# Value-output weight products of layers 1 to 5 made ahead of the layers and passed through DRAM

**Profiler page.** The page is one execution under the profiler, slowest core; times in us unless marked ns, Lnnn a source line. Parts: engine busy times, 40 slices in busy tenths (PEclk is TensorE's granted clock), DMA queues, the critical chain, the costliest instruction groups (busy, mean ns, idle before and its releaser), DMA issues.

```text
span 839.2 us, 16114 instructions; the slowest of 8 cores (829.6 to 839.2 us)
## 1 busy us (share of the span) xinstructions
PE 742.5 (88%) x5727; PEld 527.2 (63%) x5728; DVE 587.1 (70%) x1011; ACT 626.4 (75%) x1184; POOL 440.7 (53%) x274
## 2 busy tenths in 40 slices
PE   6266699995596879999999999999999999999985
PEld 2133466652463357777777777777777777777864
DVE  1699521116684977888888888888888888888442
ACT  4667474544534569888998898998898998989863
POOL 0877102121575776666655667555766566665310
PEclk9589789999599899999999999999999999999997
DMA  8920000000000001100030003001300010000000
GB/s 223 302 83 0 0 1 1 0 1 0 0 2 0 0 2 53 57 2 1 28 108 2 2 28 109 2 1 29 107 2 2 1 29 1 2 2 2 1 2 16
DMA packets 9489, 25.19 MB, mean 30 GB/s; under 512 B 2860, under 2 KB 5452, under 8 KB 8292
## 3 DMA queue, kind: packets, MB, share of 16 engines
q1 hardware_dynamic: 9412, 24.18, 9.0%
HBM read 23.85 MB, written 0.33 MB: 29 GB/s over the span
## 4 chain that ended last, share of the span: by engine, by line
PE 72%; DVE 10%; issue 7%; POOL 6%; ACT 5%; DMA 0%; SPq 0%; DVEq 0%; POOLq 0%; ACTq 0%
PE banks L1260 12%; PE banks L1030 12%; PE banks L1175 7%; PE banks L1241 7%; PE banks L1125 6%; PE banks L1321 5%; PE banks L481 4%; PE banks L467 4%; DVE h L376 3%; PE banks L1226 3%; PE banks L1352 2%; PE banks L129 2%; POOL conv_acc L801 2%; PE banks L851 1%; POOL qk_rot L1090 1%
## 5 line engine op out<-in xcount | busy, mean ns | idle before, releaser
L1210 POOL TENSOR_TENSOR prob<-prob,row_inv 128x1024 f32<-128x1024 f32 x30 | 57.1, 1903 | 169.9 <-DVE row_inv L1205 169.9
L1083 POOL TENSOR_TENSOR qk_rot<-qk_rot,rot_b 128x1024 f32<-128x1024 f32 x60 | 142.1, 2368 | 4.1 <-DVE rot_b L1077 4.1
L1030 PE MATMUL banks<-w_qk,x_a 128*128 128x512 f32 x240 | 124.1, 620 | 6.2 <-DVE x_b L1413 3.1
L1090 POOL TENSOR_TENSOR qk_rot<-qk_rot,rnorm 128x1024 f32<-128x1024 f32 x60 | 114.2, 1904 | 28.5 <-ACT rnorm L1054 28.5
L1260 PE MATMUL banks<-y_t,w_vo 128*128 128x128 f32 x960 | 128.1, 278 | 0.5 <-ACT y_t L971 0.5
L1260 PEld LDWEIGHTS banks<-y_t,w_vo 128*128 128x128 f32 x960 | 118.0, 192 | 15.5 <-issue 13.1
L1076 DVE TENSOR_TENSOR qk_rot<-banks,rot 128x512 f32<-128x512 f32 x120 | 83.0, 691 | 25.5 <-ACT qk_sq L1036 22.3
L1036 ACT ACTIVATE qk_sq<-banks 128x512 f32<-128x512 f32 x120 | 71.6, 597 | 27.5 <-PE banks L1030 24.0
L1077 DVE TENSOR_TENSOR rot_b<-banks,rot 128x512 f32<-128x512 f32 x120 | 81.7, 681 | 0.0
L1326 ACT ACT_TABLE_LOAD x60 | 77.0, 1283 | 1.1
L1125 PE MATMUL banks<-ident,qk_rot 128*128 128x128 f32 x480 | 73.7, 278 | 4.1 <-issue 2.1
(11 more groups left out here) (186 smaller groups left out, 1447.6 us busy)
## 6 DMA issues: line engine op xcount, KB each, us to landing
w_qk<-in_w_qk SPq DMA_DIRECT2D x6, 1024.0 KB, 8.5
wv_t<-in_wv_t SPq DMA_DIRECT2D x6, 512.0 KB, 3.6
w_o<-in_w_o SPq DMA_DIRECT2D x6, 512.0 KB, 4.5
w_up<-in_w_up SPq DMA_DIRECT2D x1, 2048.0 KB
w_dn<-in_w_dn SPq DMA_DIRECT2D x1, 2048.0 KB
w<-in_w SPq DMA_DIRECT2D x6, 341.0 KB, 3.0
w<-in_w SPq DMA_DIRECT2D x6, 192.0 KB, 3.0
pick<-in_pick SPq DMA_DIRECT2D x1, 768.0 KB, 7.2
```

The costliest lines, as they stand in the source:

```text
L1030: nc.tensor.matmul(bank[j % 2][:, :], x_a[:, blk(n)], w_qk[:, layer % 2, j * BANK:(j + 1) * BANK], start=True, stop=True).then_inc(S["proj ...
L1083: nc.gpsimd.tensor_tensor(both, both, rot_b[:, side * INNER:(side + 1) * INNER], ALU.add).then_inc(S["rope%d" % side], 1)
L1090: nc.gpsimd.tensor_tensor(heads, heads, rnorm[:, u, side * HEADS:(side + 1) * HEADS].unsqueeze(2).broadcast_to([P, HEADS, DH]), ALU.mult). ...
```

**Old kernel.**

| what | before |
|---|---|
| time of the profiled execution | 841.35 us |
| its span, slowest core (0) | 839.2 us |
| spans of the other seven cores | 829.6 to 834.9 us |
| median of cores 0 to 3, of cores 4 to 7 | 832.3, 831.2 us |
| busy of the span: PE, ACT, DVE, POOL | 742.5 (88%), 626.4 (75%), 587.1 (70%), 440.7 us (53%) |
| mean granted TensorE clock, core 0 | 0.947 |
| HBM read, written | 23.85 MB, 0.33 MB |

**Task.**

```python
def l2norm(t): return t / jnp.maximum(jnp.linalg.norm(t, axis=-1, keepdims=True), 1e-12)

def attn_layer(x, Wqkv, qs, ksc, Wo):            # 16 heads of 64, D = 128, windows of 32
    q, k, v = (sh(t) for t in jnp.split(x @ Wqkv, 3, -1))
    q = l2norm(q) * qs
    k = l2norm(k) * ksc
    q = q * cos * scale + rotate_half(q) * sin * scale
    k = k * cos * inv + rotate_half(k) * sin * inv
    out = local_attention(q, k, v)               # masked softmax over this window and the one before
    return out.transpose(0, 2, 1, 3).reshape(b, n, INNER) @ Wo

def ffn_layer(x, g, bln, W1, b1, W2, b2):
    xn = (x - mu) / jnp.sqrt(var + 1e-05) * g + bln
    a, gate = jnp.split(xn @ W1 + b1, 2, -1)
    return a * jax.nn.gelu(gate, approximate=False) @ W2 + b2

x = x + layernorm(ssm(layernorm(x)))             # selective scan, 16 states
x = x + layernorm(moe(layernorm(x)))             # 8 experts, top 2, 512 hidden
x = x + layernorm(dynamic_conv(layernorm(x)))    # 16 heads, 31 taps, softmax over the taps
y = layernorm(x)
for i in range(6):
    y = attn_layer(shift_tokens(y), Wqkv[i], q_scale[i], k_scale[i], Wo[i]) + y
    y = ffn_layer(shift_tokens(y), ln_g[i], ln_b[i], W1[i], b1[i], W2[i], b2[i]) + y
x = x + layernorm(y)                             # x is (4, 1024, 128) f32
```

**Modification.** The steps `vo` and `vo_keep` leave the layers' lists; the other steps keep their order. The twelve parts are numbered 0 to 11 (layer 0 first). Parts 0 and 1 stay in the SSM stage. Parts 2, 3, 4, 5, 10 and 11 are made in the six norm passes between the stages, behind the averages on TensorE and behind the Exps on ScalarE, and parts 6 to 9 in the convolution's front. Parts 0 to 3 (layers 0 and 1) go straight to the two slots of `w_vo`. Parts 4 to 11 go to a buffer `vo_out`, from there to DRAM (`vo_mem`, an internal tensor), and are loaded as layers 2 to 5 in turn, each when the layer two before has made its last output. The weight loads are split by parts, and their buffer's half is filled again as soon as its part is multiplied. The MoE's first matmul waits until part 3 is copied, and the layers start when all twelve parts are.

```diff
@@ -109,7 +109,7 @@
     k.norm_outs = k.norm_links = 0
-def norm_pass(nc, k, chunks, src, dst, res=None, ready=None):
+def norm_pass(nc, k, chunks, src, dst, res=None, ready=None, vo=None):
@@ -132,6 +132,9 @@
             pe.wait_ge(N["n_sq"], base + c + 1)
             nc.tensor.matmul(variance(c)[:, 0:n], k.mean[:, :], k.nsq[:, at:at + n], start=True,
                              stop=True).then_inc(N["n_var"], 1)
+        if vo:
+            pe.wait_ge(k.L["vo_kept"], vo)
+            layer_vo(nc, k, pe, vo, 6)
     def scalar(act):
         if ready:
@@ -147,6 +150,8 @@
             nc.scalar.activation(rstd, variance(c)[:, 0:n], ACT.Ln, bias=k.eps[:, 0:1]).then_inc(N["n_log"], 1)
             act.wait_ge(N["n_log"], base + c + 1)
             nc.scalar.activation(rstd, rstd, ACT.Exp, scale=-0.5).then_inc(N["n_rstd"], 1)
+        if vo:
+            layer_vo_keep(nc, k, act, vo, 6)
     def vector(dve):
         for c, (at, n) in enumerate(chunks):
@@ -260,7 +265,9 @@
-            layer_vo(nc, k, pe, 0, part, 2)
+            if part == 1:
+                pe.wait_ge(k.L["vo_kept"], 1)
+            layer_vo(nc, k, pe, part, 2)
@@ -453,6 +460,7 @@
+        pe.wait_ge(k.L["vo_kept"], 4)
@@ -665,6 +674,11 @@
+    def vo_front(pe, n):
+
+        pe.wait_ge(k.L["vo_kept"], n - 1)
+        layer_vo(nc, k, pe, n, 4 + 2 * (n % 2))
+
@@ -679,8 +693,13 @@
             need(pe, S["v_sub"], b - 1)
             nc.tensor.matmul(bank[b % 2][:, 0:LIVE], x_a[:, blk(b)], w_lin[:, :], start=True,
                              stop=True).then_inc(S["v_log_mm"], 1)
+            if b in (1, 2):
+                vo_front(pe, VO_CONV + b - 1)
+        vo_front(pe, VO_CONV + 2)
+        vo_front(pe, VO_CONV + 3)
         for j in range(2 * CONV[0][1]):
             turn(pe, j)
+        pe.wait_ge(k.L["vo_kept"], VO_CONV + 4)
         for c in range(2):
             n = CONV[c][1] * P
             at = slice(CONV[c][0] * P, sum(CONV[c]) * P)
@@ -718,13 +737,20 @@
             act.wait_ge(S["v_tr"], 2 * b + half + 1)
             nc.scalar.activation(turned_to(b, half), turned_from(half), ACT.Copy).then_inc(S["v_wt%d" % half], 1)
+        def vo_keep(n):
+            layer_vo_keep(nc, k, act, n, 4 + 2 * (n % 2))
+
         exps(0)
         part_of(0, 0, w, "v_norm", "v_hi")
+        vo_keep(VO_CONV + 0)
         exps(1)
+        vo_keep(VO_CONV + 1)
         part_of(0, 1, w_rest, "v_r1", "v_mid")
+        vo_keep(VO_CONV + 2)
         part_of(0, 2, w_rest, "v_r2", "v_lo")
-        for b in blocks(0):
-            turned(b, 0)
+        vo_keep(VO_CONV + 3)
+        turned(0, 0)
+        turned(1, 0)
         part_of(1, 0, w, "v_norm", "v_hi")
         part_of(1, 1, w_rest, "v_r1", "v_mid")
         part_of(1, 2, w_rest, "v_r2", "v_lo")
@@ -809,17 +835,24 @@
+    k.w_vo = k.sb("w_vo", [P, 2, HEADS, D])
+    k.vo_out = k.sb("vo_out", [P, 2, 2, HP // 2, D])
 ...
-    k.w_vo = k.sb("w_vo", [P, 2, HEADS, D])
 ...
-    k.L = k.sems("""const_loaded qk_loaded0 qk_loaded1 vo_loaded vo_kept scale_loaded0 scale_loaded1 ffn_loaded0
-        ffn_loaded1 vo_done projected rot_ready xa_ready""")
+    k.L = k.sems("""const_loaded qk_loaded0 qk_loaded1 vo_loaded0 vo_loaded1 vo_kept scale_loaded0 scale_loaded1 ffn_loaded0
+        ffn_loaded1 vo_done vo_stored0 vo_stored1 w_vo_loaded0 w_vo_loaded1 out_done projected rot_ready xa_ready""")
+
+
+VO_PARTS = 2 * DEPTH
+SPILLED = 2 * 2
+
+
@@ -833,33 +866,57 @@
         load_ffn(sp, k, dram, layer)
-def load_vo(sp, k, dram, layer):
-    at = slice(layer * P, (layer + 1) * P)
-    sp.dma_start(k.wv_t[:, :, :], dram["wv_t"][at, :, :]).then_inc(k.L["vo_loaded"], 16)
-    sp.dma_start(k.w_o[:, :, :], dram["w_o"][at, :, :]).then_inc(k.L["vo_loaded"], 16)
-
-
-def layer_vo(nc, k, pe, layer, part, first):
-
-    pe.wait_ge(k.L["vo_loaded"], 32 * (layer + 1))
-
-    need(pe, k.L["vo_kept"], 2 * layer + part)
-
-    for i in range(4):
+def load_vo(sp, k, dram, n):
+    layer, part = divmod(n, 2)
+    at, heads = slice(layer * P, (layer + 1) * P), slice(4 * part, 4 * part + 4)
+    sp.dma_start(k.wv_t[:, heads, :], dram["wv_t"][at, heads, :]).then_inc(k.L["vo_loaded%d" % part], 16)
+    sp.dma_start(k.w_o[:, heads, :], dram["w_o"][at, heads, :]).then_inc(k.L["vo_loaded%d" % part], 16)
+
+
+def layer_vo(nc, k, pe, n, first, heads=range(4)):
+
+    part = n % 2
+    pe.wait_ge(k.L["vo_loaded%d" % part], 32 * (n // 2 + 1))
+    for i in heads:
         for half in range(2):
             r, hp = 64 * half, 4 * part + i
             ins = nc.tensor.matmul(k.bank[first + half][:, i * D:(i + 1) * D], k.wv_t[r:r + 64, hp, :],
                                    k.w_o[r:r + 64, hp, :], start=True, stop=True)
-    ins.then_inc(k.L["vo_done"], 1)
-
-
-def layer_vo_keep(nc, k, act, layer, part, first):
-    act.wait_ge(k.L["vo_done"], 2 * layer + part + 1)
+    if heads[-1] == 3:
+        ins.then_inc(k.L["vo_done"], 1)
+
+
+def layer_vo_keep(nc, k, act, n, first):
+
+    layer, part = divmod(n, 2)
+    act.wait_ge(k.L["vo_done"], n + 1)
+    if n >= SPILLED + 2:
+        act.wait_ge(k.L["vo_stored%d" % part], 16 * (layer - SPILLED // 2))
     for half in range(2):
         head = HP * half + 4 * part
-        ins = nc.scalar.activation(k.w_vo[:, layer % 2, head:head + 4, :],
-                                   k.bank[first + half][:, :].rearrange("p (h d) -> p h d", h=4), ACT.Copy)
+        to = k.vo_out[:, part, half, :, :] if n >= SPILLED else k.w_vo[:, layer, head:head + 4, :]
+        ins = nc.scalar.activation(to, k.bank[first + half][:, :].rearrange("p (h d) -> p h d", h=4), ACT.Copy)
     ins.then_inc(k.L["vo_kept"], 1)
+
+
+def vo_spill(sp, k, dram):
+
+    for n in range(2, VO_PARTS):
+        if n + 2 < VO_PARTS:
+            sp.wait_ge(k.L["vo_done"], n + 1)
+            load_vo(sp, k, dram, n + 2)
+        if n >= SPILLED:
+            layer, part = divmod(n, 2)
+            sp.wait_ge(k.L["vo_kept"], n + 1)
+            to = dram["vo_mem"][layer * P:(layer + 1) * P, :, :].rearrange("p (a h) d -> p a h d", a=2)
+            sp.dma_start(to[:, :, 4 * part:4 * part + 4, :], k.vo_out[:, part, :, :, :]).then_inc(k.L["vo_stored%d" % part], 16)
+    for part in range(2):
+        sp.wait_ge(k.L["vo_stored%d" % part], 16 * (VO_PARTS - SPILLED) // 2)
+
+
+def load_w_vo(sp, k, dram, layer):
+    at = slice(layer * P, (layer + 1) * P)
+    sp.dma_start(k.w_vo[:, layer % 2, :, :], dram["vo_mem"][at, :, :]).then_inc(k.L["w_vo_loaded%d" % (layer % 2)], 16)
 def load_qk(sp, k, dram, layer):
@@ -883,15 +940,17 @@
 def layers_load_rest(sp, k, dram):
     L = k.L
-    sp.wait_ge(L["vo_done"], 2)
-    load_vo(sp, k, dram, 1)
+    for n in range(2):
+        sp.wait_ge(L["vo_done"], n + 1)
+        load_vo(sp, k, dram, n + 2)
+    vo_spill(sp, k, dram)
     for layer in range(DEPTH - 2):
-        sp.wait_ge(L["vo_done"], 2 * (layer + 2))
-        load_vo(sp, k, dram, layer + 2)
         sp.wait_ge(L["rot_ready"], layer + 1)
         load_scale(sp, k, dram, layer + 2)
         sp.wait_ge(L["projected"], 4 * NBLK * (layer + 1))
         load_qk(sp, k, dram, layer + 2)
+        sp.wait_ge(L["out_done"], NBLK * (layer + 1))
+        load_w_vo(sp, k, dram, layer + 2)
         sp.wait_ge(L["xa_ready"], NBLK * (layer + 1))
         load_ffn(sp, k, dram, layer + 2)
@@ -975,30 +1034,6 @@
-    def vo_at(g):
-
-
-        layer, part = g // NBLK + 1, g % NBLK - 3
-        return (layer, part) if part >= 0 and layer < DEPTH else None
-
-    def vo_until(g):
-
-        return 2 + sum(vo_at(i) is not None for i in range(g + 1))
-
-    def vo(pe, g, n, u):
-
-        if vo_at(g) is not None:
-
-            done(pe, g, "crossed3")
-            layer_vo(nc, k, pe, *vo_at(g), 0)
-
-    def vo_keep(act, g, n, u):
-        if vo_at(g) is not None:
-            layer, part = vo_at(g)
-
-            done(act, (layer - 1) * NBLK - 1, "out_done")
-            layer_vo_keep(nc, k, act, layer, part, 0)
-
@@ -1021,7 +1056,6 @@
-            need(pe, S["vo_kept"], vo_until(g - 1))
@@ -1254,7 +1288,10 @@
         layer = g // NBLK
         if part == 0:
             done(pe, g, "y_kept00 y_kept01 y_kept10 y_kept11")
-            pe.wait_ge(S["vo_kept"], 2 * (layer + 1))
+            if layer < 2:
+                pe.wait_ge(S["vo_kept"], 2 * (layer + 1))
+            else:
+                pe.wait_ge(S["w_vo_loaded%d" % (layer % 2)], 16 * (layer // 2))
         for i in range(4 * part, 4 * part + 4):
             hp, r = divmod(i, 2)
             ins = nc.tensor.matmul(out_bank(u, 6)[:, 0:BLK], w_vo[:, layer % 2, HP * r + hp, :], y_t[:, i, :],
@@ -1368,17 +1405,16 @@
         "tensor": [(attend, 4, 0), (heads_turn, 2, 0), (f_up, 5, "f_gates"), (heads_turn, 2, 1), (attend, 4, 1),
-                   (f_up, 5, "f_values"), (vo, 1), (score, 3, 1), (out, 4, 0), (f_down, 5), (out, 4, 1), (project, 0, 0),
+                   (f_up, 5, "f_values"), (score, 3, 1), (out, 4, 0), (f_down, 5), (out, 4, 1), (project, 0, 0),
```

(36 more changed lines are left out.)

**Predicted.** TensorE was taken to set the pace in the layers, and ScalarE's copies in chains to hurt elsewhere. The terms -10.8 + 1.2 + 0.6 + 2.2 + 1.0 gave -5.8 us; forecast 837.5 us, range 832 to 842.

**Effect.** Run time went down by 0.61%.

The changed kernel took 834.34 us (median of 18 runs) beside 841.98 us of the kernel before in the same comparison; the ratio is 0.9939, with a 95% interval from 0.9917 to 0.9961. The way to it was another one than forecast.

What follows compares the result with a forecast made beforehand.

Steps and rivals of the forecast that it cites:

- Each of the ten gives 1.08 us, 10.8 us in all: Layers 1 to 5, where TensorE sets the pace: removing ten products at about 1.08 us each takes off 10.8 us.
- The DRAM traffic has whole layers to hide in: Trip of the products through DRAM: claimed to hide behind whole layers, with no term of its own in the sum.
- 1.2 us for the first norms of the pairs, 0.6 us at the router: Norm passes: ScalarE's copies cost 0.4 us in each of three first norms; the router's matmul waits 0.6 us for copies.
- 2.2 us in the convolution's front: Convolution's front: one pair of copies delays the middle parts, another the turned weights, 2.2 us returned.
- 1 us more where the clock is low: Products made where TensorE's clock is low: each takes up to twice as long, 1 us more.

**Why the total was near and the way to it was not.**

The total: 5.8 us less were forecast, 5.1 us (3.3 to 7.0) measured. The main cause of the gain is the one forecast: the ten products left a stretch where TensorE sets the pace. The interval between two f_down steps fell from 18.41 to 17.33 us in each of the eight steady turns that had a product, 8.6 us.

**"Each of the ten gives 1.08 us, 10.8 us in all": sized too high.** Eight do. The other two, those of layer 1, lay in the filling of the pipeline, where TensorE still has gaps. With all ten left out of the kernel before, the stretch from the layers' first projection to the first f_down went from 60.5 to 59.3 us, 1.2 us for the two. At their best the layers took 547.0 us against 556.9, 9.9 less. In the changed kernel it was 8.05, as five of the eight cores met another stretch of low clock in the norms ahead of the layers and in their filling (549 us there, 547 on the three others). In the windows below the columns are start and end in us, width, the busy us and instructions of PE, PEld, DVE, ACT and POOL, then the granted clock (1.00 is 2.4 GHz throughout, 0.50 is 1.2 GHz throughout), the DMA share and GB/s. TensorE's clock fell to 0.66 early in the layers on core 5, and stayed at 1.00 on core 3 of the same execution:

```profile
276.20:280.20 4.00, 3.45 (x5) 1.05 (x6) 3.67 (x6) 1.20 (x2) 2.35 (x1) 0.66 0.11 33
```

```profile
269.90:273.90 4.00, 2.64 (x5) 0.81 (x6) 4.00 (x7) 1.20 (x2) 2.35 (x1) 1.00 0.09 28
```

**"The DRAM traffic has whole layers to hide in": the step that failed.** It holds for the loads of `w_vo` only. The stores and the weight loads of the next parts fall into the convolution's front (from its first logits to its first tap), and two things there wait for them. The buffer `vo_out` has one half per part, so ScalarE's copy of part 9 waits for the store of part 7. And SyncE's queue runs in order, so the weights of part 9, whose room was free once part 7 was multiplied, are asked for only behind the wait for the copy of part 6. The timeline of SyncE on core 5 shows it, 8.6 us between the loads of parts 8 (L872 and L873, from 198.71) and 9 (from 207.31), though part 7 was multiplied by 200.8:

```profile
198.71 0.33 SPq L872 DMA_DIRECT2D wv_t<-in_wv_t  x1
199.08 0.43 SPq L873 DMA_DIRECT2D w_o<-in_w_o  x1
206.74 0.53 SPq L912 DMA_DIRECT2D vo_mem<-vo_out  x1
207.31 0.59 SPq L872 DMA_DIRECT2D wv_t<-in_wv_t  x1
```

On four cores ScalarE waited 0.9 to 1.4 us for the store. On the others nothing waited for a store, but TensorE waited for part 9's weights 1.6 to 2.6 us, where a wait of 1.4 us for ScalarE's copy remains in any case. On all cores but core 3 the convolution's taps (from the first one to the stage's last output) took 38.4 to 39.3 us instead of 36.9, and on the three of them without a wait for the store the third and fourth group of eight transposes took 1.9 to 2.1 us together, against 1.2 on core 3.

That the waits cost, and not the traffic, is shown by two kernels. With the same bytes through DRAM but both waits taken away, the kernel took 828.74 us, its cores' spans 3.7 us less in the mean, and the layers 547.0 us. With the trip left out altogether the cores' spans were 3.0 us less. Both figures compare executions of different comparisons and may be off by about 1 us, and which of the two waits costs more was not tried. In the front and the taps they cost 2.4 us (25.1 + 38.7 against 24.5 + 36.9), more than the wait of about 1 us for the store. The rest of the 3.7 us, over 1 us, lies ahead of the layers and in their filling.

What makes the taps longer than the waits themselves is for the most part TensorE's clock. Three useless matmuls in the gap ahead of the eleventh tap brought the clock behind it from 0.59 to 1.00 and took about 1 us off the taps. The kernel without the trip has the plainest pair, in one execution: no DMA kept its core 7 waiting in the front, and it started its products and the first four groups of transposes at the same times behind the first logits as core 0, to 0.02 us, but three of the four groups of transposes took 1.06 us there and not 0.62 to 0.81, and the taps 38.4 us against 36.8. The same two stretches of the taps, from 3.9 us behind the first one, core 7 first and then core 0:

```profile
225.00:229.00 4.00, 1.88 (x15) 1.28 (x14) 0.69 (x3) 2.71 (x4) 3.86 (x5) 0.89 0.00 0
229.00:233.00 4.00, 4.00 (x23) 3.01 (x22) 2.23 (x7) 1.11 (x2) 2.80 (x5) 0.57 0.02 4
```

```profile
226.00:230.00 4.00, 2.42 (x15) 1.75 (x14) 0.69 (x3) 2.71 (x4) 3.86 (x5) 0.74 0.00 0
230.00:234.00 4.00, 4.00 (x38) 3.19 (x37) 3.39 (x11) 2.13 (x3) 3.28 (x6) 1.00 0.01 4
```

So the same work, with no wait for DRAM, took 1.6 us more in the taps where the low clock fell into their busy part. The size of a wait does not decide it either: in the changed kernel core 7 had its weights 0.1 us late and had long taps, and core 3 had them 0.5 us late and had short ones. With the waits the low clock came on seven of eight cores, without them on one of sixteen (two kernels, one profiled execution each). How a wait brings it is not shown.

DMA: Bandwidth & Descriptors, in the Trainium skill (Anatomy of one DMA, for a DMA that GpSimd issues), puts a fixed cost of about 2.0 us on a DMA, most of it the receipt of the last write, and the rest at bytes over 436e9 a second; for 512 KB, by its fit, an estimate of some 3.2 us. The stores here are issued by SyncE, and no run shows one by GpSimd. The quickest lie near that figure and the others above it: the eight stores on core 5 landed 3.0 to 7.1 us after issue, median 4.2.

**"1.2 us for the first norms of the pairs, 0.6 us at the router": the first too high, the second right.** The norms before the MoE went from 8.9 to 9.7 us, those before the convolution from 8.9 to 9.1, and ahead of the layers from 10.6 to 10.7 where the clock stayed high: 1.1 us in all against 1.8. The router's matmul starts 0.79 us behind the last multiplication of VectorE and not 0.15, as it waits for the copies: 0.64 us. What is left, 0.1 to 0.2 us for each of the three pairs and some 0.5 in all, is what the copies in the first norms cost, where 1.2 had been put.

**"2.2 us in the convolution's front": right in place for the wrong reason.** The front grew by 0.5 us only, and with no waits on DRAM it was 0.1 us shorter than before. There the last product ends just before the transposes, and the third and fourth group of eight take 0.62 us each instead of 1.06. The delay of the copies shows later: GpSimd's split of the second chunk starts 0.8 us later against the first tap, VectorE waits 3.73 us for GpSimd instead of 2.94, and the taps take 36.9 us against 36.1.

**"1 us more where the clock is low": too small, and put in the wrong place.** It had been put on the products themselves. The clock cost in other stages: 1 to 1.6 us in the taps, and ahead of the layers and in their filling 1.6 and 1.9 us on five of eight cores. The latter two come and go: four of eight cores had them with no products in the convolution at all, two of eight with none of the ten products made, one of eight before the change, and one of sixteen in the two kernels with the waits on DRAM taken away. So the waits are not needed for them. TensorE: Matmul & The Clock Gate, in the Trainium skill (What's actually happening), says that "the default state is throttled, and activity releases the throttle"; the traces agree, with PE busy 1.89 of 4 us ahead of the stretch at 0.59, and 3.52 of 4 ahead of the one at 1.00.

So the sum was near by balance, and that is luck: too much gained (10.8 for 8 to 10), and about as much returned as forecast (5.0): 1.8 us by the work itself (0.8 + 0.2 + 0.1 in the norms, -0.1 + 0.8 in the convolution) and 3.7 by waits that the forecast had excluded, with the low clock that went with them.

What stays open: the metric is the slowest core, and this one stands 6.9 us above the median core before (839.3 against 832.4, medians over the executions), 3.3 after, and 8.2 with all ten products left out. The gain on the median core alone is 3.8 us. Whether the products, made where TensorE was idle, steady the slowest core was not tried. Nor is it shown what brings the low clock ahead of the layers and early in them; it came without waits on DRAM as well, and filling the gap in the taps did not remove the one early in the layers. And the MoE took 83.5 us on twenty of the forty cores of the five kernels with products in the norms ahead of it, and, leaving aside four cores with 92 to 94 us, on four of twenty in the three kernels without; whether the products or chance did it was not tried.

**What to carry to other kernels.**

Work taken off the engine that sets the pace gives its full time only in turns where that engine has no gap; count those turns, and leave out the filling and the draining. Before work goes into "idle" time elsewhere, follow what it waits for, and in which in-order queue that wait stands: the copies and matmuls cost some 2 us here, one missing buffer and one load issued behind an unrelated wait together 3.7 in the mean of the cores, to about 1 us. A wait of 1 us ahead of a stage can go with a loss larger than itself in that stage, by TensorE's clock: look at the granted clock there, core by core, and not at one core alone.

**What was not expected of the hardware.**

The same store of 512 KB took between 3.0 and 7.1 us to land on one core of one execution, so whether a copy that needed its room waited, and for 0.5 or 3.3 us, differed from core to core and from one kernel to the next; with the waits gone all eight cores agreed to 0.1 us in the convolution and to 0.4 us in the layers. Two cores of one execution, with the same work at the same times and no wait for a DMA, took 36.8 and 38.4 us for the taps, and what differed was the granted clock: 1.00 on one and 0.57 on the other in the same 4 us of them. And work added to an idle TensorE made a stretch slightly shorter: with four products in its front, and nothing waiting for DRAM, the convolution had its first tap 24.5 us after its first logits, against 24.7 with none.
